# Four stages of a fused attention and MLP block with their loops written out on four engines

## What was changed

`steps` gets an argument `flat`. With it all the tiles of the stage are taken as head, so no loop is left and every wait target and offset is a constant. It is given in the four stages for TensorE, VectorE, ScalarE and GpSimd; the calls of SyncE, which issues the loads and stores, stay as they were. The order of the instructions of each engine is the same.

```diff
@@ -74,11 +74,11 @@
         return self.reg * (per // ring) + (self.off // ring * per + extra)
 
 
-def steps(eng, tiles, depth, unroll, body, peel=0, start=0, after=None):
-
-
-
-    head = -(-max(depth, peel) // unroll) * unroll
+def steps(eng, tiles, depth, unroll, body, peel=0, start=0, after=None, flat=False):
+
+
+
+    head = tiles if flat else -(-max(depth, peel) // unroll) * unroll
     turns = (tiles - head) // unroll
     for s in range(start, head):
         body(Step(None, s, tiles), s % unroll, lambda d, s=s: 0 <= s - d < tiles)
...
-            steps(pool, TILES, 3, 2, body, after=after)
+            steps(pool, TILES, 3, 2, body, after=after, flat=True)
...
-            steps(act, TILES, 3, 2, body)
+            steps(act, TILES, 3, 2, body, flat=True)
...
-            steps(pe, TILES, 3, 2, body)
+            steps(pe, TILES, 3, 2, body, flat=True)
...
-            steps(dve, TILES, 3, 2, body, after=after)
+            steps(dve, TILES, 3, 2, body, after=after, flat=True)
...
-            steps(pe, HEADS, LAST, RING, body, LAST + 2)
+            steps(pe, HEADS, LAST, RING, body, LAST + 2, flat=True)
...
-            steps(pe, TILES, LAST, 2, body, LAST + 1, after=after)
+            steps(pe, TILES, LAST, 2, body, LAST + 1, after=after, flat=True)
```

More of the change, by code:

```diff
@@ L1003, in body @@
                     maxima(dve, s, slot, 4)
-            steps(dve, HEADS, LAST, RING, body, LAST + 2, after=after)
+            steps(dve, HEADS, LAST, RING, body, LAST + 2, after=after, flat=True)
         def scalar(act):
@@ L1040, in body @@
                         act.activation(vs[:, slot % 2, :, 0:HD], v, ACT.Copy).then_inc(vh_ok, 1)
-            steps(act, HEADS, LAST, RING, body, LAST + 2)
+            steps(act, HEADS, LAST, RING, body, LAST + 2, flat=True)
         def gpsimd_ahead(pool, i):
@@ L1068, in body @@
                     pool.tensor_tensor(pl[:, r, cols], pf[:, j - 1, 0:n], ph[:, r, cols], ALU.subtract).then_inc(pl_ok, 1)
-            steps(pool, HEADS, LAST, RING, body, LAST + 2)
+            steps(pool, HEADS, LAST, RING, body, LAST + 2, flat=True)
         def values_read(sp):
@@ L1458, in body @@
                     read(s)
-            steps(pe, TILES, LAST, 2, body, LAST + 2, after=after)
+            steps(pe, TILES, LAST, 2, body, LAST + 2, after=after, flat=True)
         def scalar(act, after):
@@ L1573, in body @@
                     gains_of_reads(s, p, 1)
-            steps(act, TILES, LAST, 2, body, LAST + 2, after=after)
+            steps(act, TILES, LAST, 2, body, LAST + 2, after=after, flat=True)
         def gpsimd(pool, after):
@@ L1635, in body @@
                     gains(s, q)
-            steps(pool, TILES, LAST, 2, body, LAST + 2, after=after)
+            steps(pool, TILES, LAST, 2, body, LAST + 2, after=after, flat=True)
         def vector(dve):
@@ L1734, in body @@
                     invert_sums(dve, 1)
-            steps(dve, TILES, LAST, 2, body, LAST + 2)
+            steps(dve, TILES, LAST, 2, body, LAST + 2, flat=True)
         return dict(sync_ahead=sync_ahead, vector_ahead=vector_ahead, prepare_sync=prepare_sync, prepare_scalar=prepare_scalar,
@@ L2086, in body @@
                     evacuate(s, 3)
-            steps(act, TILES, LAST, 2, body, LAST + 1, start=1, after=after)
+            steps(act, TILES, LAST, 2, body, LAST + 1, start=1, after=after, flat=True)
         def gpsimd(pool, after):
@@ L2135, in body @@
                     gains(s, p)
-            steps(pool, TILES, LAST, 2, body, LAST + 1, after=after)
+            steps(pool, TILES, LAST, 2, body, LAST + 1, after=after, flat=True)
         def vector(dve, after, amid):
@@ L2197, in body @@
                     statistics(s, 1 - p)
-            steps(dve, TILES, LAST, 2, body, LAST + 1, after=after)
+            steps(dve, TILES, LAST, 2, body, LAST + 1, after=after, flat=True)
         first = Step(None, 0, TILES)
```

## What the kernel has to compute

```python
def layer(h):                                    # h = layernorm(x), seen as (b, l, 512, 4)
    qkv = rat_read(h, read_w, gamma, beta, 3)    # 4 -> 3 per column, normalized over 512
    q, k, v = (part @ qkv_w[i].T for i, part in enumerate(split(qkv, 3)))
    q, k = rope(q, pos), rope(k, pos)            # 16 heads of 32
    s = where(causal, q @ k.T / sqrt(32), -1e30)
    o = softmax(s) @ v
    h = rat_write(h, o, attn weights)            # product 512 -> 520 + 112, softplus, exp, gates
    g, u = split(rat_read(h, ..., 2), 2)
    m = silu(g @ win[0].T) * (u @ win[1].T)      # 512 -> 2048
    return rat_write(h, m, mlp weights)          # product 2048 -> 520 + 112

x = x + layer(layernorm(x))
x = x + layernorm(x) @ dequant(wq, scale, zp).T + bias   # 2048 -> 2048
```

## Where the time went without the edit

| what | before |
|---|---|
| time, median of 3 runs | 2215.07 us |
| profiled execution, time | 2211.53 us |
| profiled execution, span | 2209.4 us |
| TensorE busy | 2083.5 us (94%) |
| VectorE busy | 1486.3 us (67%) |
| ScalarE busy | 1086.3 us (49%) |
| GpSimd busy | 1166.0 us (53%) |
| "issue" in the chain that ended last | 8% |
| instruction queues q8 and q14 | 58 and 46 packets, 0.95 and 0.38 MB |

### Profiler output for the unedited kernel

The page is one execution under the profiler, slowest core; times in us unless marked ns, Lnnn a source line. Parts: engine busy times, 40 slices in busy tenths (PEclk is TensorE's granted clock), DMA queues, the critical chain, the costliest instruction groups (busy, mean ns, idle before and its releaser), DMA issues.

```text
span 2209.4 us, 34739 instructions
## 1 busy us (share of the span) xinstructions
PE 2083.5 (94%) x11176; PEld 1700.7 (77%) x11176; DVE 1486.3 (67%) x1982; ACT 1086.3 (49%) x1700; POOL 1166.0 (53%) x717
## 2 busy tenths in 40 slices
PE   6989889999997899799999999999889999999999
PEld 4777766666665788688888899999678878887887
DVE  6787866777775898535655427667877675657563
ACT  3444447888895788631322336665633222323231
POOL 0111127899897777500000058777667676666464
PEclk9999997999999999899999999999999999999999
DMA  5678763334324766477898748787999699897796
GB/s 191 210 228 252 244 215 95 102 97 108 99 74 120 268 231 225 165 228 257 297 325 282 243 152 303 295 306 285 343 338 304 216 314 326 287 306 254 260 324 205
DMA packets 259946, 517.57 MB, mean 234 GB/s; under 512 B 21081, under 2 KB 136793, under 8 KB 241282
## 3 DMA queue, kind: packets, MB, share of 16 engines
q1 hardware_dynamic: 259842, 516.24, 70.0%
HBM read 360.45 MB, written 155.45 MB: 233 GB/s over the span
## 4 chain that ended last, share of the span: by engine, by line
PE 57%; POOL 10%; DVE 9%; DMA 8%; issue 8%; ACT 5%; SPq 1%; DVEq 0%; POOLq 0%; ACTq 0%
PE s_m_psG L2359 8%; PE s_m_psU L2359 8%; POOL s_a_pl L1068 8%; PE s_psF L2955 7%; PE s_psF L2956 7%; PE s_psF L2957 7%; PE s_w_psA L1923 5%; PE s_w_psB L1923 5%; DMA s_q_xc<-xP 4%; DMA s_f_xs<-xnT 2%; PE s_w_psT L1955 1%; PE s_w_psR L1422 1%; PE s_psO L923 1%; DVE s_w_ab L1691 1%; PE s_psS L868 1%
## 5 line engine op out<-in xcount | busy, mean ns | idle before, releaser
L1068 POOL TENSOR_TENSOR s_a_pl<-s_a_pf,s_a_ph 128x1024 fp32r<-128x1024 f32 (+1 forms) x128 | 279.9, 2216 | 36.0 <-ACT s_a_pf L1024 35.9
L2911 POOL TENSOR_TENSOR s_f_xs<-s_f_xl,s_f_xs 128x1024 f32<-128x1024 f32 x80 | 208.4, 2605 | 141.9 <-DMA s_f_xs<-xnT 141.7
L2095 POOL TENSOR_TENSOR s_w_yl<-s_w_y,s_w_yh 128x1024 fp32r<-128x1024 f32 x32 | 76.1, 2400 | 365.6 <-ACT s_w_yh L2003 365.6
L951 DVE TENSOR_REDUCE s_a_mx<-s_psS 128x1 f32<-128x896 f32 (+2 forms) x248 | 179.2, 754 | 77.8 <-PE s_psS L874 77.7
L2784 ACT ACTIVATE s_f_xh<-s_f_xs 128x1024 fp32r<-128x1024 f32 x80 | 84.9, 1061 | 288.0 <-POOL s_f_xs L2911 288.0
L2835 DVE TENSOR_TENSOR s_f_xl<-s_f_xs,s_f_xh 128x1024 fp32r<-128x1024 f32 x80 | 102.1, 1277 | 163.3 <-ACT s_f_xh L2784 163.3
L448 POOL TENSOR_TENSOR s_q_qk<-s_q_ra,s_q_rb 128x1024 f32<-128x1024 f32 x16 | 37.7, 2358 | 274.4 <-DVE s_q_rb L691 274.4
L2955 PE MATMUL s_psF<-s_f_wh,s_f_xh 128*128 128x512 f32 x448 | 175.6, 392 | 5.8 <-DVE s_f_acc L2852 5.4
L2957 PE MATMUL s_psF<-s_f_wh,s_f_xl 128*128 128x512 f32 x448 | 174.8, 390 | 0.0
L2956 PE MATMUL s_psF<-s_f_wl,s_f_xh 128*128 128x512 f32 x448 | 174.8, 390 | 0.0
L1021 ACT ACTIVATE s_a_ph<-s_psX 128x1024 fp32r<-128x1024 f32 (+1 forms) x160 | 150.4, 940 | 44.2 <-PE s_psX L903 43.1
(11 more groups left out here) (332 smaller groups left out, 6336.2 us busy)
## 6 DMA issues: line engine op xcount, KB each, us to landing
s_f_xl<-xnT SPq DMA_DIRECT2D x112, 512.0 KB, 5.5
s_f_xs<-xnT SPq DMA_DIRECT2D x80, 512.0 KB, 6.9
s_q_xt<-xT SPq DMA_DIRECT2D x16, 1024.0 KB, 7.5
s_q_xc<-xP SPq DMA_DIRECT2D x16, 1024.0 KB, 9.9
hsD<-s_q_hs SPq DMA_DIRECT2D x16, 1024.0 KB, 4.8
s_w_hin<-hsD SPq DMA_DIRECT2D x16, 1024.0 KB, 4.9
hs<-s_w_res SPq DMA_DIRECT2D x16, 1024.0 KB, 3.8
s_m_raw<-giT SPq DMA_DIRECT2D x32, 512.0 KB, 5.8
```

Of the source, the lines that this page charges most:

```text
L951: dve.tensor_reduce(mx[:, slot % 2, qi:qi + 1], psS[:, off:off + (qi + 1) * P], AX, ALU.max).then_inc(mx_ok, 1)
L1068: pool.tensor_tensor(pl[:, r, cols], pf[:, j - 1, 0:n], ph[:, r, cols], ALU.subtract).then_inc(pl_ok, 1)
L2911: pool.tensor_tensor(xs[i % 3][:], xl[u % 4][:].bitcast(F32), xs[i % 3][:], ALU.add if product(u)[1][1][2] > 0 else ALU.subtract).then_inc ...
```

## On the chip

New time over old: 0.9964, so close to no change.

The changed kernel takes 2210.22 us, the median of 22 runs (2201.46 to 2212.93), against 2216.97 us of the kernel before, also 22 runs (2207.31 to 2223.39). The ratio is 0.9964, with a 95% interval of 0.9954 to 0.9974: 8.0 us faster, 5.8 to 10.2. (The two medians by themselves differ by 6.75 us, the two means by 7.6.) A second series of the same two kernels, 12 and 17 runs, gave 0.9979 (0.9961 to 0.9997): 4.7 us, 0.7 to 8.6.

A forecast was written before the change was run, and what follows sets the result against it. Register work on the chain between the engines was taken to bound the kernel. Write 1's 7 us, QKV's 8, attention's 2 and write 2's 1 make 18 of 2215 us, less 3 moving to other waits: 2200 us, range 2186 to 2212.

The forecast's parts named there:

- The direction: Whole kernel: faster by over 0.2% at chance 0.84, within 0.2% at 0.11, slower at 0.05.
- second term, QKV: QKV: 1.3 us from each of six turns of 34 us, 8 us; the load and SyncE's own registers stay.
- no engine is idle for its registers alone: Where the change acts: only register work on the chain between the engines was taken to count.
- Write 1: 7 us forecast: Write 1: of 1.9 us register pieces in a 27 us turn, some 1.4 us go; five turns give about 7 us.
- the other 0.5 us: Write 1: what stays of the 1.9 us a turn after 1.4 go, as a constant wait keeps its own gap.
- Attention: 2 us forecast: Attention: 10.38 us a head written out against 10.46 around the loop's start, 2 us over 24 heads; other register work hides.
- Write 2: 1 us forecast: Write 2: filled by TensorE's products, so given only 1 us of gain.
- The way to the other side: QKV and the writes: late fetches of straight code stall engines, some 25 us on top, ending at 2225 us; no separate chance.

## Afterwards

### Why the prediction was wrong

Forecast were 2200 us, a gain of 15 us from the 2215.07 us that were known; measured were 2210.2 us, a gain of 8.0 us (5.8 to 10.2) from 2217.0. The time lies in the range, 2186 to 2212, near its upper end. The direction held, and so did the place in write 1; the sum was nearly twice too large, and its second term, QKV, was hardly there.

**The main cause of the gain, as far as it is shown, is register work on VectorE in write 1.** Its twelve steady tiles took 161.4 and 161.5 us in two profiles with loops and 157.5 us in each of three profiles with write 1 written out, 4.0 us less. With write 1 alone written out the kernel took 2214.2 us, 2.9 us less than before, with an interval from 6.7 faster to 0.9 slower; with VectorE alone written out there, 3.0 of the 4.0 us were gone. Most of it sits in one place: between two VectorE instructions of which the second waits for the first (L1698 and L1704), register instructions that begin when the first has ended hold the second up by 0.22 and 0.43 us in turn, against 0.03 us with constants, and L1698 itself comes 0.09 us later. The prediction opened with the statement that no engine is idle for its registers alone; here VectorE is.

**Write 1: 7 us forecast, 4.0 measured. The step that failed** was to add up the register pieces and the "issue" gaps of the chain, 1.9 us a turn, and to let 1.4 of them go. Measured is 0.8 us a turn. A piece in the chain is not a cost by itself. In one turn of the chain before, 786.83 to 813.80 us, all such pieces together are 2.9 us, and 2.1 of these fall in time in which VectorE or ScalarE is executing an instruction. At the turn of the loop the chain had 0.06 and 0.23 us of registers and issue and more of the kind, but the two VectorE instructions around it start 0.61 us apart in the loop and 0.61 us apart in straight code. On ScalarE 0.31 us of the kind lie inside the four activations of L1531, of which the second starts 0.36 us after the first, with registers and with constants. The forecast let the other 0.5 us stay, as a gap that a constant wait keeps; where the gain arose there is none of note: with constants L1704 starts 0.03 us after L1698 has ended. In this trace registers cost time where an engine waits first and starts the register work after the wait. The Trainium skill has, in Perfetto Trace Analysis, section Sequencer Loop, how the two kinds are handled: engine instructions are pushed into a queue, where they wait for semaphores, while control instructions are executed by the sequencer. By that rule register work that follows queued engine instructions runs beside them, and the 0.61 us on both sides agree. Behind a wait for the engine's own last result they do not run beside it: the register instruction at L1700 starts 0.03 us after L1698 has ended.

A second limit kept the gain in write 1 small. VectorE's own path became 1.0 us a turn shorter, the turn only 0.72, because with constants, as the chain of waits shows, the tile is held by the path from VectorE over ScalarE and TensorE and back, where VectorE waits 0.64 us a tile instead of 0.49.

**QKV: 8 us forecast, about 0.2 measured.** Five turns took 170.8 to 171.0 us with loops and 170.3 and 171.1 us written out, leaving out one profile of each kind that has a turn of over 36 us; with these the means are 171.4 and 171.7 us, so no gain is shown. The forecast left the load in its sum as a fixed length that stays, and took 1.3 us a turn from the work beside it. Most of what went wrong is the same over-count: with xc's load cut to 8 columns, so that next to nothing waited for it, the turn went from 32.24 to 31.80 us by the change, 0.44 us and not 1.3. The load took nearly all of that as well: with its full length in the ring, VectorE waited for it 22.5 to 23.4 us in five turns with loops and 24.6 to 26.0 us written out, and the turn kept its 34.2 us. What gives these loads their time, SyncE's issue behind ScalarE's last read, was not taken apart further.

**Attention: 2 us forecast, 0.2 measured.** It rested on a difference of 0.08 us a head between two rows; in the kernel after, the same two stretches of straight code differ by 0.02 us a head, and the whole stage took 330.8 and 331.0 us before and 330.5 and 330.4 us after, and over all profiles 330.9 us with loops and 330.7 written out. That register work hides there was right; that it hides behind TensorE and VectorE handing a bank over was not tested by itself.

**Write 2: 1 us forecast.** From the first to the last start of one of its products (L1923, s_w_psA<-s_w_wh,s_w_yh) it took 277.2 and 277.0 us before and 276.8 and 277.8 us after, and 280.1 us in the kernel in which only write 1 kept its loops, where it began 2 us sooner behind write 1: no gain.

**The way to the other side**, late instruction fetches for 25 us, did not come: the instruction queues moved 1.98 MB instead of 1.33 and no stage got longer beyond chance.

What stays open: the stages add up to 4 to 5 us, the first series measured 8.0 (5.8 at least), the second 4.7. The two halves of the change taken alone, write 1 and all but write 1, measured 2.9 and 1.1 us, 4.0 together, each with an interval of about 4 us to either side. The interval of the first series begins 1 us above what the stages show. FFN alone scatters by 8 us, and whether the rest is chance or a small shift in it was not settled.

### What to carry to other kernels

A software pipeline with written-out first steps carries its own control: compare a steady tile of the straight part with a tile inside the loop in the profile before. Here write 1 showed 13.13 against 13.43 and 13.55 us, which prices the change at 3.6 us (0.3 and 0.42 over five turns) without any sum of register pieces. Do so only with rows that repeat: the same comparison in attention, 31.14 against 31.37 us for three heads, gave the prediction 2 us that did not come; there the two straight stretches already differ by 0.10 us (31.14 before, 31.24 after). Price register work by the distance between the starts of the two engine instructions around it, not by the pieces in a chain, and count on it where the engine has to wait for its own last result or another's. Then look for the path that comes next: VectorE's was 1.0 us a turn shorter here and the turn 0.72.

### What the runs showed of the hardware

A register instruction on VectorE took 0.04 to 0.05 us with a gap of 0.03 to 0.05 us around it, and 0.17 us behind the last of three (0.05 us in the kernel in which only write 1 kept its loops); one of them and a semaphore instruction, between an instruction and the one that waits for it, made 0.22 us, three of them 0.43, and constant waits 0.03. The branch of the loop, with 0.61 us between the VectorE instructions around it, cost nothing, as an instruction was running beside it. A steady stage repeats to 0.1 us over 157 us from run to run, and to 0.02 us a tile, while FFN, which loads 192 pieces of half a MB, scatters by 8 us of 600; that the loads are the reason is not shown.
